# Layer 2's closing ELU by groups of four blocks, and layer 1's one-hots turned and handed over in two parts

### Which function is being tuned?

```python
def _L1_gnn_ref(node_features, edge_index, edge_attr, W1, b1, W2, b2, U1, ub1, U2, ub2, gamma, beta):
    row, col = (edge_index[0], edge_index[1])
    edge_features = jnp.concatenate([node_features[row], node_features[col], edge_attr], axis=-1)
    messages = jax.nn.softplus(edge_features @ W1 + b1) @ W2 + b2
    aggregated = jax.ops.segment_sum(messages, row, num_segments=node_features.shape[0])
    ...
def _L2_gnn_ref(x, edge_index, W, attn):
    ...
    h_prime = jax.ops.segment_sum(edge_e[:, None] * h[dst], src, num_segments=N)
    h_prime = h_prime / (rowsum[:, None] + EPS)
    return jax.nn.elu(h_prime)
...
for each of the four layers:
    h = jnp.maximum(_layernorm(x, axis=-1), 0.0)
    x = x + layer(h, ...)
```

### What was edited?

VectorE's division runs in 13 groups and signals each one. ScalarE makes the negative part (Relu of -x) and its exponential by groups, and VectorE adds the positive part to X in one operation over all places, then exp - 1 by groups. In the message stage the one-hots are turned as three and two, in PSUM banks 4 and 5, with a signal after each part; ScalarE's copies become 384 and 256 columns with a signal each, and TensorE's multiplication waits before tile 0 and before tile 3.

```diff
         def hot_turn_ps(q):
-            return PS[4 + q // 4][:, P * (q % 4):P * (q % 4) + P]
+            return PS[4 + q // 3][:, P * (q % 3):P * (q % 3) + P]
...
-                    pe.wait_ge(s_hot_turned, n)
-                for q in range(H):
-                    last = nc.tensor.transpose(hot_turn_ps(q), hot1[u][:, q, :], ident[:, :])
-                last.then_inc(s_hot_turn, 1)
+                    pe.wait_ge(s_hot_turned, 2 * n)
+                for part in ((0, 1, 2), (3, 4)):
+                    for q in part:
+                        last = nc.tensor.transpose(hot_turn_ps(q), hot1[u][:, q, :], ident[:, :])
+                    last.then_inc(s_hot_turn, 1)
...
-                pe.wait_ge(s_hot_turned, n + 1)
                 if not (first(i) and u == 0):
                     pe.wait_ge(s_sum1, n)
                 for q in range(H):
+                    if q in (0, 3):
+                        pe.wait_ge(s_hot_turned, 2 * n + 1 + q // 3)
                     last = nc.tensor.matmul(own_ps(q), tw[:, (h * H + q) * P:(h * H + q + 1) * P],
...
-                act.wait_ge(s_hot_turn, n + 1)
                 if not (first(i) and u < 2):
                     act.wait_ge(s_own, n - 1)
-                nc.scalar.activation(to[:, 0:512], PS[4][:, :], ACT.Copy)
-                nc.scalar.activation(to[:, 512:640], PS[5][:, 0:P], ACT.Copy).then_inc(s_hot_turned, 1)
+                act.wait_ge(s_hot_turn, 2 * n + 1)
+                nc.scalar.activation(to[:, 0:3 * P], PS[4][:, 0:3 * P], ACT.Copy).then_inc(s_hot_turned, 1)
+                act.wait_ge(s_hot_turn, 2 * n + 2)
+                nc.scalar.activation(to[:, 3 * P:5 * P], PS[5][:, 0:2 * P], ACT.Copy).then_inc(s_hot_turned, 1)
...
-            act.wait_ge(s_fin2, 2)
-            nc.scalar.activation(BT[:, :, :], BT[:, :, :], ACT.Exp).then_inc(s_fin2a, 1)
+
+            def rise2(i):
+                act.wait_ge(s_fin2, 2 + i)
+                act.sem_inc(s_idleA, 1)
+                at = bass.ds(4 * i, 4)
+                step(nc.scalar.activation(CT[:, at, :], BT[:, at, :], ACT.Relu, scale=-1.0))
+                act.sem_inc(s_idleA, 1)
+                nc.scalar.activation(CT[:, at, :], CT[:, at, :], ACT.Exp, scale=-1.0).then_inc(s_fin2a, 1)
+            repeat(act, GROUPS, rise2, done)
...
-            step(v.tensor_tensor(BT[:, :, :], ACC[:, :, 0:D], spread(small[:, 6, :], NB), ALU.mult))
-            step(v.tensor_scalar(CT[:, :, :], BT[:, :, :], 0.0, None, ALU.max))
-            v.tensor_scalar(BT[:, :, :], BT[:, :, :], 0.0, None, ALU.min).then_inc(s_fin2, 1)
-            dve.wait_ge(s_fin2a, 2)
-            step(v.scalar_tensor_tensor(CT[:, :, :], BT[:, :, :], -1.0, CT[:, :, :], ALU.add, ALU.add))
-            step(v.tensor_tensor(X[:, :, :], X[:, :, :], CT[:, :, :], ALU.add))
+
+            def level2(i):
+                at = bass.ds(4 * i, 4)
+                v.tensor_tensor(BT[:, at, :], ACC[:, at, 0:D], spread(small[:, 6, at], 4), ALU.mult).then_inc(s_fin2, 1)
+            repeat(dve, GROUPS, level2)
+            dve.wait_ge(s_fin2, GROUPS + 1)
+            step(v.scalar_tensor_tensor(X[:, :, :], BT[:, :, :], 0.0, X[:, :, :], ALU.max, ALU.add))
+
+            def add2(i):
+                at = bass.ds(4 * i, 4)
+                dve.wait_ge(s_fin2a, 2 + i)
+                done(v.scalar_tensor_tensor(X[:, at, :], CT[:, at, :], -1.0, X[:, at, :], ALU.add, ALU.add))
+            repeat(dve, GROUPS, add2, done)
+            done.wait()
```

### Where does the old version spend its time?

One profiled execution on the slowest core, in us unless ns is written; L12 is line 12 of the kernel. 1 busy time (PEld: TensorE's weight loads), 2 busy tenths in 40 slices (PEclk: granted clock), 3 DMA queues, 4 the chain that ended last, 5 costly groups with the idle time before them and its releaser, 6 DMA issues.

```text
span 5172.4 us, 89227 instructions
## 1 busy us (share of the span) xinstructions
PE 2877.6 (56%) x17877; PEld 2410.3 (47%) x17878; DVE 3001.0 (58%) x8990; ACT 1405.2 (27%) x3703; POOL 3493.7 (68%) x4307
## 2 busy tenths in 40 slices
PE   5755555451566666666677776555555555435540
PEld 1444444441266666666567776334444444324430
DVE  6755555558522222222477777756666666659995
ACT  1000000000322222222377776343333333331110
POOL 1677777771067777777788886057777777557763
PEclk7766666665788888988899999765555555568875
DMA  2122222220033333333333332022222222210001
GB/s 67 40 51 52 52 52 52 52 52 12 7 95 100 100 99 99 100 99 99 84 84 85 85 84 58 5 65 52 52 53 52 52 52 52 35 30 4 3 3 38
DMA packets 361936, 298.04 MB, mean 58 GB/s; under 512 B 82916, under 2 KB 320180, under 8 KB 361510
## 3 DMA queue, kind: packets, MB, share of 16 engines
q0 software_dynamic: 92960, 164.77, 12.7%
q1 hardware_dynamic: 264836, 131.56, 10.4%
q10 hardware_dynamic: 4098, 1.25, 0.1%
HBM read 230.88 MB, written 69.68 MB: 58 GB/s over the span
## 4 chain that ended last, share of the span: by engine, by line
POOL 35%; issue 27%; PE 16%; DVE 10%; DMA 7%; ACT 2%; POOLq 2%; DVEq 1%; ACTq 0%; SPq 0%
POOL mrow L543 11%; POOL rows L543 11%; DMA messages<-mrow,pidx 6%; POOL messages L579 5%; PE PS L897 5%; POOL edge L646 4%; PE PS L909 4%; PE PS L884 2%; POOL idxs L519 1%; PE PS L807 1%; POOL mrow L654 1%; ACT turned L1205 1%; PE PS L843 1%; PE PS L683 1%; PE PS L845 1%
## 5 line engine op out<-in xcount | busy, mean ns | idle before, releaser
L579 POOL DMA_INDIRECT messages<-mrow,pidx x830 | 816.1, 983 | 331.5 <-issue 249.0
L543 POOL DMA_INDIRECT rows<-table,idxs x840 | 801.5, 954 | 260.5 <-issue 204.1
L543 POOL DMA_INDIRECT mrow<-table,idxs x830 | 794.5, 957 | 229.3 <-issue 202.4
L830 PE MATMUL PS<-ident,onehot 128*128 128x128 f32 x830 | 231.9, 313 | 380.2 <-DVE onehot L1506 377.6
L1639 DVE TENSOR_SCALAR mrow<-pay 128x10 f32 (+1 forms) x166 | 27.3, 164 | 703.9 <-DMA messages<-mrow,pidx 703.9
L1498 DVE TENSOR_TENSOR ACC<-ACC,PS 128x129 f32 x830 | 239.7, 289 | 335.2 <-PE PS L733 233.0
L1506 DVE TENSOR_TENSOR onehot<-PS,dst_rel 128x640 f32<-128x640 f32 x474 | 387.0, 817 | 12.0
L646 POOL DMA_INDIRECT edge<-table,idxs x306 | 290.2, 948 | 86.5 <-issue 75.8
L897 PE MATMUL PS<-Hn,turned 128*128 x1680 | 233.5, 287 | 163.7 <-ACT turned L1205 163.7
L830 PEld LDWEIGHTS PS<-ident,onehot 128*128 128x128 f32 x830 | 129.7, 156 | 409.9 <-issue 204.4
L733 PE MATMUL PS<-rows,onehot 128*128 128x129 f32 x840 | 175.2, 381 | 231.9 <-DMA rows<-table,idxs 159.7
(11 more groups left out here) (471 smaller groups left out, 8588.0 us busy)
## 6 DMA issues: line engine op xcount, KB each, us to landing
edge<-in_edge_attr_dram SPq DMA_DIRECT2D x830, 64.0 KB
rows<-messages SPq DMA_DIRECT2D x280, 66.0 KB
mrow<-messages SPq DMA_DIRECT2D x280, 66.0 KB, 1.9
pay<-messages SPq DMA_DIRECT2D x280, 66.0 KB, 1.9
rows<-table,idxs POOLq DMA_INDIRECT x840
mrow<-table,idxs POOLq DMA_INDIRECT x830
messages<-mrow,pidx POOLq DMA_INDIRECT x830
edge<-table,idxs POOLq DMA_INDIRECT x306, 2.3
```

The lines of the kernel that those rows point to most:

```text
L543: nc.gpsimd.indirect_dma_start(rings[h // 2][:, j % R, 0:width], None, table[:, :], bass.IndirectOffsetOnAxis(idxs[:, j:j + 1], 0)).then_i ...
L579: nc.gpsimd.indirect_dma_start(messages[:, :], bass.IndirectOffsetOnAxis(pidx[:, j:j + 1], 0), mrow[:, j, :], None, bounds_check=E - 1, oo ...
L830: nc.tensor.transpose(turn_ps(q)[:, 0:P], onehot[:, h * H + q, :], ident[:, :])
```

### What were the times without the change?

| what | value |
|---|---|
| time, median of 3 | 5172.55 us |
| the profiled execution's own time, its span | 5174.19 us, 5172.4 us |
| busy over the span: TensorE, VectorE, ScalarE, GpSimd | 2877.6, 3001.0, 1405.2, 3493.7 us |
| message stage, 2600 to 3150 us, busy: TensorE | 417.46 us |
| the same, VectorE | 411.33 us |
| the same, ScalarE | 393.11 us |
| the same, GpSimd | 465.72 us |
| the same, granted TensorE clock, DMA share | 1.00, 0.37 |
| chain of waits, 2880 to 2920 us, by line | TensorE L897 34.4%, L909 27.9%, L884 14.0%; issue 13.9%; ScalarE L1205 7.0%, L1204 1.6% |

### Did it help?

New time over old: 0.9929, so faster.

The changed kernel takes 5133.45 us, the median of 4 runs (5130.06 to 5138.5), beside 5170.44 us for the kernel before: 0.9929 of it, with a 95% interval of 0.9912 to 0.9946. That is 37 us less, where 66 us were forecast, and the time lies 3.45 us above the range's end of 5130 us.

The account below looks back on a forecast made before the run. It took SyncE's loads to become the message stage's bound at about 3.68 us a unit; 55 us saved there plus 11 us at layer 2's end made 66 us, giving 5106 us, range 5091 to 5130 us.

Parts of the forecast that it names:

- the range's end of 5130 us: Whole kernel: the slow end of the predicted range, standing for a message-stage unit near 3.8 us.
- main term: Message stage: SyncE's loads become the bound at about 3.68 us a unit, saving 0.33 us times 168 units, 55 us.
- Layer 2's end: Layer 2's end, 34.4 us before: grouped VectorE loops 15.9 us plus whole-table addition 7.1 us, 23 us, saving 11 us.
- ScalarE's part: Layer 2's end: ScalarE's work was to run beside VectorE's 23 us.
- TensorE's loop: Message stage: the earlier first copy takes 0.45 to 0.5 us a unit out, so the loop turns in about 3.55 us.
- the loads would be the bound: Message stage: SyncE's five loads start only every 3.67 us, so they bound a unit at about 3.68 us.
- The 3.67 us: Message stage, ring's first pass: spacing of SyncE's five-load starts with nothing holding it, 2535.29 to 2538.96 us.
- The way to the slower side: Message stage: denser matmuls lower TensorE's clock to 0.8, adding 0.75 us a unit, time near 5200 us; slower 0.02.
- The sum: Message stage and layer 2's end together: 55 us and 11 us saved, 66 us in all.
- the low end: Whole kernel: 5091 us, the fast end of the range, with TensorE's loop as the message stage's bound.

### Why was the prediction right in kind and its main term twice too large?

**The cause.** The change took about 0.5 us a unit out of the loop of TensorE and ScalarE's copies, and the kernel got 0.16 us of it in each of 168 units, because SyncE's sequence for the five loads of a unit (a register load of their row numbers, most often 1.07 us, then five issues 0.52 us apart) takes 3.85 us on average and became the bound. In the changed kernel SyncE's lines are three quarters of the chain of waits in this stage and its list shows no wait over 550 us; before, it was not in the chain. With SyncE's register load of row numbers taken out of the changed kernel, the message stage fell from 662.6 to 602.3 us and the time from 0.9929 to 0.9813 of the kernel before; the same removal in the kernel before left it at 0.9994. That shows both halves of the claim: SyncE holds the stage after the change, and did not before.

**Layer 2's end** was forecast to save 11 us, from two loops of 13 grouped operations and one addition over the whole table, 23 us in all. It takes 23.05 us instead of 34.5, and that half alone measured 0.9975 (0.9965 to 0.9985) of the kernel before. This term was right. ScalarE's part ran beside VectorE's, as forecast.

**TensorE's loop** was forecast to turn in about 3.55 us a unit once the first copy is handed over early. With the register load taken out, so that SyncE no longer held it, it turned in 3.49 us. This step was right too, and a little cautious.

**That the loads would be the bound** was right as a mechanism. The step that failed is the size of this term: the unit of SyncE was put at 3.67 to 3.68 us, so 0.33 us were to be saved in each of 168 units, 55 us; measured are 3.85 us, 0.16 us and 27.5 us. The range's high end of 5130 us stood for a unit near 3.8 us, so it was passed too. The 3.67 us came from the first pass over the ring, in which SyncE waits for nothing (the five intervals of that pass run from 3.14 to 4.09 us). But that pass is written out ahead of the loop and is not the loop's own code: in the loop most units also have addresses computed from the counter and semaphore instructions, 0.23 us with their gaps, so a plain unit takes 3.90 us. Two things move the mean from there. The turn of the loop, once in six units, adds 0.33 us, and another unit of the six takes 0.13 us more; and in two units of eight the register load takes 0.52 us instead of 1.07, and the unit about 3.37 us. Without these short loads, which the forecast did not count on, the unit would be near 3.98 us (an estimate from these figures) and the gain close to nothing: that the stage gained 27.5 us owes something to luck. That the short instructions make the difference is read from the trace; no run took them away, and why some register loads are short stays open.

The kernel before had a row that gave the right size. It is SyncE's wait list, 2600 to 3150 us (L433 issues the loads, L909 is TensorE's sum that frees a ring place):

```profile
SPq L433 <- PE PS L909: 21.4, 54, 0.7
```

In 137 units SyncE waited 21.4 us for TensorE to free a ring place, 0.16 us a unit. A loop of 4.01 us whose second runner has 0.16 us of slack can shrink by 0.16 us: 168 times that is 26 us, and 27.5 were measured. The forecast used the time of an unhindered pass, where the slack in the steady loop was the number to take.

The Trainium skill, page "Perfetto Trace Analysis", section "Identifying the Most-Contended Engine", takes the engine with the highest occupancy as the one to optimize first, and judges DMA apart, by which of its resources binds. By occupancy alone that would be GpSimd in the changed kernel, with 493.13 of 550 us; the run without the register load, which left GpSimd's work as it was and made the stage 60 us shorter, does not agree. SyncE issues and loads registers only, and none of that is counted as busy in this profile.

**The way to the slower side**, a lower granted TensorE clock under denser matmuls, did not come: the granted clock stands at 1.00 in 2600 to 3150 us before and after, with TensorE's busy time up from 417.46 to 458.48 us.

**The sum.** The message stage and layer 2's end together gave 38.9 us; the spans of the two traces differ by 35.7 us, since the part ahead of the message stage, which is the same in both, took 5.8 us longer in the second trace and the rest 2.6 us less. The medians differ by 37 us. One bound of the forecast does not come out of its own figures: the low end, 5091 us, was to have TensorE's loop as the bound, but 3.55 us a unit and layer 2's 11 us give 5084 us.

### What carries over to other kernels?

When a wait is taken out of a loop, the gain ends at the slack of the next runner of that loop, and the queue that issues the loads is a runner even though it shows no busy time: read how long it waits in each turn of the steady loop, and take no more than that. A pass that is peeled off ahead of a loop can understate the loop, because it lacks the loop's waits, its address arithmetic and its turn (here 3.67 us against 3.90 for a plain unit). And an overhead that costs nothing today (the register load of 1.07 us, worth nothing in the kernel before) can be the largest price after the next change: without it the changed kernel's stage was 60 us shorter.

### What did the runs show of the hardware?

Reading five row numbers into SyncE's registers takes 1.07 us in most units and 0.52 us in the shortest, as long as two issues or one: an issue takes 0.33 us and the next follows 0.52 us after its start. In an earlier part of the changed kernel SyncE reads one row number at a time (L467, 830 times): 0.27 us in the median, 0.26 at the least. The Trainium skill, page "DMA: Bandwidth & Descriptors", section "Latency and other measured facts", gives about 600 ns as the floor of such a load; the shortest of five numbers here, 517 ns, lies a little under that, the shortest of one number, 262 ns, well under it, and the usual one of five at 1.07 us well over it.

TensorE kept its granted clock of 1.00 in the denser stage, as said above; and the transfers, at 88 GB/s in the changed kernel, went to 97 GB/s when the register load was left out and rows of nearly the same places were read, so that 88 GB/s was not a bound of the transfers themselves.
